# Attention over a paged cache: the last quarter of a query projection, with its squares and rotation, moved behind the turning of new keys

### Which function is being tuned?

```python
q = jnp.einsum('bsd,ed->bse', x, Wq).reshape(bsz, seqlen, HQ, D)
k = jnp.einsum('bsd,ed->bse', x, Wk).reshape(bsz, seqlen, HK, D)
v = jnp.einsum('bsd,ed->bse', x, Wv).reshape(bsz, seqlen, HK, D)
q = _rope(_rmsnorm(q, q_norm_w), pos)
k = _rope(_rmsnorm(k, k_norm_w), pos)
...
scores = jnp.einsum('bqhd,bkhd->bhqk', q, k_all) * SCALE
scores = jnp.where(valid[:, None, None, :], scores, -1e+30)
probs = jax.nn.softmax(scores, axis=-1)
o = jnp.einsum('bhqk,bkhd->bqhd', probs, v_all)
return jnp.einsum('bse,de->bsd', o.reshape(bsz, seqlen, HQ * D), Wo)
```

### What does the change do?

In slot 2 TensorE does three of the four chunks of the second query projection (9 of 12 matmuls of 128x512); the last three matmuls follow in slot 3, behind the turning of the new keys. Its semaphore `q_mm` is signalled there. On ScalarE and VectorE, slot 2 (the squares and the rotation of that query half) moves in step 3 from its place in the first part of the step to the end, behind slot 3 (evacuation of the new keys). In the passage ahead of the loop the order becomes 0, 1, 3, 2 on ScalarE and VectorE too. No work is added or removed.

```diff
--- before.py
+++ after.py
@@ -1208,7 +1208,7 @@
                     m = n * J + j
                     if not (last and j == J - 1):
                         exps(m + 1, j + 1)
-                    if j in (1, 2, 3) and not last:
+                    if j in (1, 2) and not last:
                         slot(n, j - 1, n + 1)
                     if not (first and j == 0):
                         o_evac(n if j > 0 else n - 1, m - 1, (j - 1) % J)
@@ -1219,6 +1219,8 @@
                         kt_evac(m + 3, j + 3)
                     if j in (3, 4, 5) and not last:
                         slot(n, j, n + 1)
+                    if j == 3 and not last:
+                        slot(n, j - 1, n + 1)
                     if last and j == 2:
                         act.wait_ge(s["f_in"], 16 * len(factors))
                         act.activation(ABH[:, 0, 0, :], AB[:, 0, :], ACT.Copy).then_inc(s["ab_hi"], 1)
@@ -1232,7 +1234,7 @@
                     act.wait_ge(s["mf"], c + 1)
                     act.activation(MT[:, 0, c, :], WT[:, c, :], ACT.Copy).then_inc(s["mt_hi"], 1)
 
-                for j in range(4):
+                for j in (0, 1, 3, 2):
                     slot(None, j, 0)
                 kt_evac(0, 0)
                 slot(None, 4, 0)
@@ -1390,10 +1394,10 @@
                 lengths(0)
                 for b in range(BT):
                     mask(0, b)
-                for j in range(7):
+                for j in (0, 1, 3, 2, 4, 5, 6):
                     slot(None, j, 0)
                     if j in (0, 2, 3):
-                        part = slice({0: 0, 2: NT // 4, 3: NT // 2}[j], {0: NT // 4, 2: NT // 2, 3: NT}[j])
+                        part = slice({0: 0, 3: NT // 4, 2: NT // 2}[j], {0: NT // 4, 3: NT // 2, 2: NT}[j])
                         ins = dve.memset(Y[:, part, :], 0.0)
                 ins.then_inc(s["y_add"], 1)
                 dve.wait_ge(s["y_add"], 1)
@@ -1455,8 +1459,8 @@
                     mm3(pe, o, lambda h: VN[:, b, h, v * HD:(v + 1) * HD],
                         lambda h: PT[:, j % 2, h, CL:CL + P], False, True).then_inc(s["pv_mm"], 1)
 
-                def project(nn, bank, w, cols, g):
-                    for c in range(KC):
+                def project(nn, bank, w, cols, g, chunks=range(KC)):
+                    for c in chunks:
                         last = mm3(pe, bank[:, 0:WQ], lambda h: res["x3T"][:, h, c, ds(g * P, P)],
                                    lambda h: w(h, c, cols), c == 0, c == KC - 1)
                     return last
@@ -1494,13 +1498,14 @@
                     if j == 2:
                         pe.wait_ge(s["rope"], nn * 3 + 1)
                         pe.wait_ge(s["vh_lo"], nn + 1)
-                        project(nn, PB[0], wq, WQ, g).then_inc(s["q_mm"], 1)
+                        project(nn, PB[0], wq, WQ, g, range(KC - 1))
                     if j == 3:
                         pe.wait_ge(s["roped"], nn * 3 + 1)
                         pe.wait_ge(s["rope"], nn * 3 + 2)
                         for h in range(2):
                             last = pe.transpose(PB[1][:, h * P:(h + 1) * P], TK[:, h * HD:(h + 1) * HD], res["identf"][:, :])
                         last.then_inc(s["kn_mm"], 1)
+                        project(nn, PB[0], wq, WQ, g, (KC - 1,)).then_inc(s["q_mm"], 1)
                     if j in (4, 5):
                         pe.wait_ge(s["roped"], nn * 3 + j - 2)
                         if j == 4:
```

### Where does the old version spend its time?

The page is one execution under the profiler, slowest core; times in us unless marked ns, Lnnn a source line. Parts: engine busy times, 40 slices in busy tenths (PEclk is TensorE's granted clock), DMA queues, the critical chain, the costliest instruction groups (busy, mean ns, idle before and its releaser), DMA issues. The chain is left out here.

```text
span 2891.9 us, 86041 instructions
## 1 busy us (share of the span) xinstructions
PE 2685.2 (93%) x27500; PEld 1813.2 (63%) x27500; DVE 2042.1 (71%) x5511; ACT 2095.6 (72%) x5577; POOL 1239.6 (43%) x1737
## 2 busy tenths in 40 slices
PE   1789788799999999999999999999999999999999
PEld 1454444366666666666666666666666666666664
DVE  5667677577777777777776777777777777777774
ACT  4546545387777777777777777777777777777773
POOL 4010110255555555555544444445444455555532
PEclk7999999899999999999999999999999999999999
DMA  5646555533333344433333434333334433333333
GB/s 185 192 147 232 168 171 173 211 122 120 121 125 127 120 152 137 157 120 120 120 123 116 165 127 153 120 120 120 125 128 164 145 123 120 120 121 125 128 127 120
DMA packets 110580, 405.59 MB, mean 140 GB/s; under 512 B 16275, under 2 KB 41171, under 8 KB 77011
## 3 DMA queue, kind: packets, MB, share of 16 engines
q0 software_dynamic: 38720, 273.17, 27.7%
q1 hardware_dynamic: 71826, 132.01, 13.8%
HBM read 349.55 MB, written 47.19 MB: 137 GB/s over the span
## 5 line engine op out<-in xcount | busy, mean ns | idle before, releaser
L1272 DVE SCALAR_TENSOR_TENSOR PH<-SS,st,PH 128x544 f16<-128x544 f32 x512 | 463.3, 905 | 1.3 <-ACT PH L1190 1.3
L1190 ACT ACTIVATE PH<-SS,st 128x544 f16<-128x544 f32 x512 | 382.7, 747 | 67.1 <-DVE st L1268 58.9
L109 PE MATMUL bank<-PT,KV 128*128 128x128 f16 x2048 | 370.2, 219 | 35.7 <-ACT PT L1197 35.7
L1259 DVE COPY SS<-SN 128x32 f32<-128x32 f32 x512 | 125.6, 245 | 387.0 <-PE bank L111 366.3
L1148 ACT ACTIVATE SS<-SS,st 128x544 f32<-128x544 f32 x512 | 388.4, 759 | 0.1
L1260 DVE CUSTOM_DVE_ANT_0 SS<-bank,MK,mnew 128x512 f32<-128x512 f32 x512 | 381.1, 744 | 0.0
L1442 PEld LDWEIGHTS bank<-ident,PH 128*128 128x128 f16 x4096 | 293.6, 98 | 123.9 <-issue 12.5
L111 PE MATMUL bank<-PT,KV 128*128 128x128 f16 x2048 | 369.5, 219 | 0.0
L110 PE MATMUL bank<-PT,KV 128*128 128x128 f16 x2048 | 369.5, 219 | 0.0
L1196 ACT ACTIVATE PT<-bank 128x512 f32<-128x512 f32 x512 | 303.2, 592 | 72.7 <-PE bank L1443 72.5
L1051 POOL DMA_INDIRECT KV<-kv_split,ic x256 | 298.1, 1164 | 107.0 <-issue 77.2
(11 more groups left out here) (278 smaller groups left out, 7591.0 us busy)
## 6 DMA issues: line engine op xcount, KB each, us to landing
wqkv<-in_bulk SPq DMA_DIRECT2D x72, 512.0 KB, 4.3
w_split<-wqkv SPq DMA_DIRECT2D x80, 256.0 KB
kv_split<-wqkv SPq DMA_DIRECT2D x128, 128.0 KB
wqkv<-w_split SPq DMA_DIRECT2D x24, 512.0 KB, 4.6
WO<-w_split SPq DMA_DIRECT2D x16, 512.0 KB, 5.3
VN<-VH SPq DMA_DIRECT2D x256, 32.0 KB, 1.8
YT<-in_x SPq DMA_DIRECT2D x4, 1024.0 KB, 6.4
x_rows<-X SPq DMA_DIRECT2D x4, 1024.0 KB, 4.3
```

What stands on the lines that cost most here:

```text
L109: pe.matmul(psum, left(0), right(0), start=first, stop=False, skip_group_check=True)
L1190: act.activation(PH[:, j % 2, 0, :], SS[:, j % 2, :], ACT.Copy, scale=st[:, j % 2, 4:5]).then_inc(s["ph_hi"], 1)
L1272: dve.scalar_tensor_tensor(PH[:, j % 2, 1, :], SS[:, j % 2, :], st[:, j % 2, 4:5], PH[:, j % 2, 0, :], ALU.mult, ALU.subtract).then_inc(s[ ...
```

### What were the times without the change?

| | |
|---|---|
| median of 3 runs | 2895.36 us (2893.89 to 2897.27) |
| profiled execution, its own time | 2893.71 us |
| its span, mean granted TensorE clock | 2891.9 us, 0.979 |
| PE (TensorE matmul) busy | 2685.2 us, 93% of the span |
| PEld (TensorE weight load) busy | 1813.2 us, 63% |
| DVE (VectorE) busy | 2042.1 us, 71% |
| ACT (ScalarE) busy | 2095.6 us, 72% |
| POOL (GpSimd) busy | 1239.6 us, 43% |
| PE busy from 700 to 2700 us | 1970.99 of 2000 us |

### Faster or slower?

New time over old: 1.0068, so slower.

| | before | after |
|---|---|---|
| median | 2896.32 us (4 runs, 2893.89 to 2897.74) | 2914.62 us (4 runs, 2912.66 to 2917.53) |
| ratio | | 1.0068, 95% interval 1.0056 to 1.0080 |
| span of the profiled execution | 2891.9 us | 2915.8 us |
| first to last evacuation of new keys (L1180) | 549.3 to 2782.6: 2233.3 us | 553.1 to 2805.2: 2252.1 us |
| one pass (from one such evacuation to the next), median | 35.37 us | 35.72 us |

The kernel is 18.3 us slower by the medians. The loop alone is 18.8 us longer between the first and the last evacuation of new keys; of the rest of the difference of the two spans, 3.8 us lie ahead of the first of them. That start varies in any case: the five traces of this case have it between 548.6 and 553.1 us, and the one at 548.6 has the changed order ahead of the loop too.

The account below looks back on a forecast made before the run. TensorE was taken to set the attention loop's time. The moved wait was put at about +9 us, +38 us in all with the held copy, about half of that second term taken: 2914 us predicted, range 2884 to 2938.

Parts of the forecast that it names:

- The pace is TensorE's: Attention loop: TensorE sets the time; its only regular wait from 700 to 2700 us is `weigh(3)`'s, about 0.48 us a pass.
- the wait of `weigh(3)` goes: Step 3's evacuation comes about 0.9 us earlier, `weigh(2)` starts 0.65 us earlier, so `weigh(3)` should not wait.
- The wait moves to `weigh(4)` and grows: Squares and rotation, now later, delay step 4's second evacuation; `weigh(4)` begins 0.14 us later a pass, about +9 us.
- the count: Predicted clock of one pass: rotation ends 1507.9, step 4's second evacuation starts 1509.4, `weigh(4)` at 1509.77, before 1509.63.
- GpSimd's addition would hold VectorE's copy: GpSimd's long addition would start about when VectorE copies step 6's new scores, and may hold that copy.
- `weigh(5)` would wait: If the copy is held, step 5's evacuation comes later and `weigh(5)` waits too, 0.45 us more a pass.
- 38 us in all: Loss stated if `weigh(4)` is later and the held copy also makes `weigh(5)` wait: +38 us.
- first term: The wait moved on to `weigh(4)` and grown: +0.14 us times 63 passes, about +9 us.
- second term: VectorE's copy held by GpSimd's addition, `weigh(5)` waiting 0.45 us more a pass; about half of it taken.
- The other side: Moved ScalarE and VectorE work 0.3 us sooner, no copy held, half the old wait gone: about 2883 us; faster 0.23.

### Why was the prediction right, and where it was not?

**Main cause.** The change took away a wait of TensorE and made a longer one a step later. Before, `weigh(3)` (the weighing of values by step 3's probabilities, done in step 4) waited 0.48 us for step 3's turned probabilities, since ScalarE ran the squares of the second query half ahead of evacuating them (copying them out of PSUM). After, the squares and the rotation run ahead of step 5's exponentials and sum, behind which step 4's evacuation stands in ScalarE's program; `weigh(4)`, one step on, waits 0.70 us. Counted from the start of that projection, `weigh(3)` came 0.65 us sooner and `weigh(4)` 0.20 us later; with what follows a pass is 0.34 us longer, and the loop of 64 passes 18.8 us (two of its passes became shorter). With VectorE's sum put between the pieces of the rotation, `weigh(4)` came 0.63 us sooner and the loop lost 12.4 of those 18.8 us: the rotation ahead of the sum is shown as a part of the cause; the part of the squares is read from the trace alone. With the order changed but the projection not split, the loop was 59.8 us longer than before and `weigh(4)` 0.85 us later: the order is what costs, and the split, under that order, gives back about two thirds of it. The split with the old order was not run.

**The pace is TensorE's, and the wait of `weigh(3)` goes.** Right. It started 0.65 us sooner and waited for nothing.

**The wait moves to `weigh(4)` and grows, by 0.14 us a pass.** Right in kind, a little small: 0.20 us were measured (from the count's own rounded 1509.4 and 0.34 us it would be 0.11). Each link of the count (squares, end of the rotation, sum, writing of the probabilities, evacuation) is seen in that order in the trace, at most 0.2 us off its forecast place; step 4's last evacuation was counted at 1522.4 on the clock of the pass after and began at 1522.48. The effect is the small difference of two larger ones: the start of step 3 came 0.65 us sooner, and `weigh(4)` began 0.85 us later than the work ahead of it let it. (The waits listed, 0.48 and 0.70 us, are shorter than these, since they count from the modelled end of the matmul ahead.)

**GpSimd's addition would hold VectorE's copy, `weigh(5)` would wait, 0.45 us more a pass.** The hold came: the copy (of new scores, ahead of step 6's exponentials) took 1.18 us in place of 0.18, and step 5's evacuation, which `weigh(5)` needs, came 0.44 us later. The added wait did not: `weigh(5)` was as much later as `weigh(4)` (0.21 and 0.20 us). The step that failed is that this lateness was put on top of `weigh(4)`'s: step 5's evacuation had 0.23 us to spare before, `weigh(4)`'s delay had already moved `weigh(5)` by 0.20, and the two took up the 0.44 but for 0.01. What did come behind is smaller: 0.12 us more between `weigh(5)` and the scoring of new keys, which needs the second half of the turned queries. ScalarE now comes to evacuating that half without a gap from step 5's late evacuation, 0.31 us behind `weigh(5)` in place of 0.20. With GpSimd's addition put behind the copy, the copy took 0.18 us and this gap closed by 0.10 us, but the addition then came 0.47 us later, `weigh(5)` moved by 0.11, and the loop was only 1.4 us shorter; so what the hold costs by itself stays open.

Nor does the sum add up as it says: 38 us in all less the first term's 9 leaves 29, and half of that gives 2919 us; 2914 is the old time plus half of the whole 38. So 2914 us against 2914.62 measured is luck in part: without the second term the count would have said 2904, with half of it 2919, and the 18.8 us of the loop are made of a first term that was too small (0.20 in place of 0.14 us a pass) and a second that was smaller and came in another place (0.12 us ahead of the new keys).

**The other side, a net gain to 2883 us if the moved work ran 0.3 us sooner and half the old wait went.** (Half of 0.48 us over 63 passes is 15 us, which gives 2880.) It did not run sooner: the squares began at 1517.99 and the rotation ended at 1521.05 of a pass in which the count, moved to the clock of that pass, had 1518.02 and 1520.87.

### What carries over to other kernels?

When a piece of work stands in an engine's way, moving it later in that engine's order does not remove it: ask which product of the same engine the bottleneck needs next, and whether it now stands behind the piece. Here step 4's evacuation had about 0.8 us to spare before the change (it began at 1508.52, TensorE follows one 0.32 us later, and `weigh(4)` came at 1509.63), less than the squares (1.5 us) and the rotation (1.3 us) put ahead of it. It came 0.99 us later in the pass, and what was beyond the time to spare, 0.20 us, is what TensorE lost there. Delays in a chain need not add up: step 5's evacuation, 0.44 us late with 0.23 us to spare, cost `weigh(5)` nothing beyond the 0.20 us that TensorE was already behind. Of two changes made together one can hide the other's cost: under the new order, splitting the projection gained 0.65 us a pass, and the order lost more; and clearing most of the wait that they left, by putting VectorE's sum between the pieces of the rotation, brought up the next one, 0.38 us for GpSimd, whose last operation had no time to spare in the kernel before.

### What did the runs show of the hardware?

Two VectorE operations from SBUF to SBUF that met a GpSimd addition of 128x512 float32 did not end before it: a copy of 128x32 took 1.18 us (1521.34 to 1522.52) beside an addition from 1521.23 to 1522.49, and 0.18 us with the addition put behind it; the writing of low probabilities took 1.87 us before the change (1508.35 to 1510.22) beside an addition from 1508.34 to 1509.62, where others take 0.77. The Trainium skill, "SBUF — State Buffer", section "SBUF: two separate sides", describes an exclusive lock of a port pair shared by the two engines, held for the whole instruction by whichever starts first; on VectorE's side it names operations in a two-port mode and those with two SBUF inputs. The trace agrees, with the copy ending 0.03 us after the addition, though no run shows in which mode the copy ran. Not every operation was held: the rotation's first operation, which reads PSUM, took 0.69 us with no GpSimd arithmetic beside it and 0.68 us before the change, with GpSimd's multiplication running (1504.97 to 1506.40). What a hold costs the kernel is another question: freeing the copy shortened the loop by 1.4 us, with GpSimd's own work put off by 0.47 us for it.
